# Four recurrent layers: the 64 low features of two sequences laid side by side on 128 partitions

**Profile.** One profiled execution on the slowest core, in us unless ns is written; L12 is line 12 of the kernel. 1 busy time (PEld: TensorE's weight loads), 2 busy tenths in 40 slices (PEclk: granted clock), 3 DMA queues, 4 the chain that ended last, 5 costly groups with the idle time before them and its releaser, 6 DMA issues.

```text
span 1746.8 us, 35220 instructions
## 1 busy us (share of the span) xinstructions
PE 1621.0 (93%) x10817; PEld 1272.4 (73%) x10817; DVE 1494.6 (86%) x3350; ACT 1131.1 (65%) x2491; POOL 806.5 (46%) x1356
## 2 busy tenths in 40 slices
PE   3699999999999999999999996899999999999995
PEld 2487888788888888888888884566666666666653
DVE  4699999999999999999999994678788878878864
ACT  2465566576666666666666661577777777777763
POOL 6666643323333323333333313555655565555542
PEclk9799999999999999999999997899999999999997
DMA  7121100000000000000000000000000000000000
GB/s 154 28 51 23 23 10 1 1 28 1 0 1 1 1 1 0 0 1 1 1 1 0 1 1 1 1 2 11 11 10 10 14 10 10 14 10 10 10 16 24
DMA packets 16393, 21.42 MB, mean 12 GB/s; under 512 B 2928, under 2 KB 13808, under 8 KB 16304
## 3 DMA queue, kind: packets, MB, share of 16 engines
q1 hardware_dynamic: 13232, 14.01, 2.5%
q0 software_dynamic: 3072, 6.30, 2.2%
HBM read 13.62 MB, written 6.29 MB: 11 GB/s over the span
## 4 chain that ended last, share of the span: by engine, by line
DVE 41%; PE 41%; issue 12%; ACT 2%; POOL 2%; DVEq 2%; DMA 0%; ACTq 0%; POOLq 0%
PE bank L730 5%; DVE hs_h L1223 5%; DVE uc_l L1192 5%; DVE xs L1174 4%; PE bank L687 4%; PE bank L701 4%; DVE stats L1150 4%; PE bank L714 3%; PE bank L673 3%; DVE x L1256 3%; PE bank L666 3%; DVE uc_h L1192 3%; PE bank L563 3%; PE bank L676 3%; PE bank L667 2%
## 5 line engine op out<-in xcount | busy, mean ns | idle before, releaser
L401 POOL TENSOR_TENSOR lnt<-mv,const 128x4 f32<-128x4 f32 x64 | 73.0, 1141 | 508.7 <-DVE mv L1165 508.6
L1002 ACT ACTIVATE probs<-bank 128x512 f32<-128x512 f32 x384 | 207.0, 591 | 132.1 <-PE bank L714 129.4
L1333 DVE TENSOR_REDUCE mx<-bank 128x2 f32<-128x512 f32 x384 | 246.0, 682 | 22.2 <-PE bank L701 20.9
L554 PE MATMUL bank<-ht,w_uv 128*128 128x512 f32 x576 | 173.9, 412 | 17.4 <-ACT sv_l L963 12.7
L714 PE MATMUL bank<-q_t,k_t 64*128 64x256 f32 x768 | 156.5, 351 | 8.5 <-ACT probs L1002 5.5
L1192 DVE SCALAR_TENSOR_TENSOR uc_l<-u_l,vec,uc_l 64x512 f32<-64x512 f32 x192 | 143.1, 745 | 8.5 <-ACT uc_l L902 3.1
L554 PEld LDWEIGHTS bank<-ht,w_uv 128*128 128x128 f32 x576 | 110.1, 196 | 48.6 <-issue 14.8
L1192 DVE SCALAR_TENSOR_TENSOR uc_h<-u_h,vec,uc_h 128x512 f32<-128x512 f32 x192 | 141.1, 735 | 3.7 <-ACT uc_h L905 3.7
L701 PE MATMUL bank<-k_t,q_t 64*128 64x256 f32 x768 | 136.1, 316 | 6.1 <-DVE mx L1333 2.6
L887 ACT ACTIVATE u_l<-bank,vec 64x512 f32<-64x512 f32 x64 | 43.9, 685 | 149.1 <-PE bank L554 149.1
L563 PE MATMUL bank<-ucr_h,w_z 128*128 128x512 f32 x320 | 132.3, 414 | 2.1 <-ACT ht L931 2.1
(11 more groups left out here) (170 smaller groups left out, 4602.5 us busy)
## 6 DMA issues: line engine op xcount, KB each, us to landing
out_dram<-y_out SPq DMA_DIRECT2D x32, 192.0 KB, 2.0
raw_uv<-w_uv_dram SPq DMA_DIRECT2D x4, 576.0 KB, 4.1
raw_z<-w_z_dram SPq DMA_DIRECT2D x4, 576.0 KB, 5.2
emb<-embedding_dram,idx POOLq DMA_INDIRECT x64, 3.7
q_t<-mx_t SPq DMA_DIRECT2D x64, 6.0 KB
w_o<-w_o_dram SPq DMA_DIRECT2D x1, 768.0 KB, 5.3
bo_row<-bout_dram SPq DMA_DIRECT2D x4, 96.0 KB, 5.8
w_qkv<-w_qkv_dram SPq DMA_DIRECT2D x1, 288.0 KB, 6.5
```

The costliest lines, as they stand in the source:

```text
L554: last = nc.tensor.matmul(out[:], w, r[:], start=(k == 0), stop=(k == len(passes) - 1))
L1002: last = act.activation(probs[:, (s + g // 2) % 2, g % 2, 2 * j * S:2 * (j + 1) * S], B_ST[j][:], ACT.Exp, scale=float(DH) ** -0.5)
L1333: last = nc.vector.tensor_reduce(mx[:, s, :, j * H // 2 + g], B_S[j][:].rearrange("p (t k) -> p t k", t=2), AX, ALU.max)
```

**Old kernel.**

| | before |
|---|---|
| median of 3 runs | 1760.36 us (1753.91 to 1764.37) |
| the profiled execution's own time | 1748.64 us |
| its span in the profile | 1746.8 us |
| TensorE (PE) busy | 1621.0 us, 93% |
| VectorE (DVE) busy | 1494.6 us, 86% |
| ScalarE (ACT) busy | 1131.1 us, 65% |
| GpSimd (POOL) busy | 806.5 us, 46% |
| mean granted TensorE clock | 0.97 |

**Computes.**

```python
def _block(x, g, bt, Wi, bi, cw, cb, wd, bd_, wB, bB_, wC, bC_, wo, bo):
    h = _layernorm(x, g, bt)
    uv = h @ Wi.T + bi
    u, v = (uv[..., :D], uv[..., D:])
    uc = _dwconv_causal(u, cw, cb)               # 4 taps
    delta = jax.nn.softplus(uc @ wd.T + bd_)
    Bm = uc @ wB.T + bB_
    Cm = uc @ wC.T + bC_
    y = _selective_scan(uc, delta, Bm, Cm)       # h = h*exp(-delta) + uc*Bm;  y = sum(h*Cm)
    y = y * jax.nn.sigmoid(v)
    return x + (y @ wo.T + bo)

x = embedding[tokens] + pos_enc[:S][None]
for l in range(L):                               # L = 4, D = 192
    x = _block(x, ...)
```

**Modification.** The low features of the two sequences lie one above the other on partitions 0 to 63 and 64 to 127, with 256 columns, instead of side by side on 64 partitions with 512 columns (`half(b)` is the half of sequence b). ScalarE, which reads the low part from a bank where it stands on 64 partitions, writes each sequence with its own instruction. VectorE's low taps, input, scan and product with C each run on 128 partitions by 256. The low B product is made into one bank for both sequences, with weights padded by zeros: ten passes of 256 columns instead of five of 512. The low output products and column sums take 64 rows each, from alternating halves. Besides, VectorE's statistics come before the taps, GpSimd's bias comes one step later and waits for the previous rests, the low gate is made before the high one with a semaphore of its own, and y's columns are spread over two banks.

```diff
-Z_H, Z_LC, B_L, B_H, C_H, Z_COLS = 0, 128, 256, 320, 448, 576
+Z_H, Z_LC, B_PAD, B_H, C_H, Z_COLS = 0, 128, 256, 448, 576, 704
+B_LOW = (B_PAD + 64, B_PAD)
...
-        sv_l = sa("sv_l", [P, 2, 2 * S])
+        sv_l = sa("sv_l", [P, 2, S])
...
+        def half(b):
+            return slice(b * LO, (b + 1) * LO)
...
                 wait(pool, xs_ready, n + 1)
+                wait(pool, uc_ready, n - 1)
...
-                bias_rows(at(1))
...
                 inverse_deviation(at(-1))
+                bias_rows(at(0))
...
+            def b_low_product(l, s, out):
+                for b in range(2):
+                    c, w_s, q = slice(B_LOW[b], B_LOW[b] + HI), l % 2, slice(b * S, (b + 1) * S)
+                    passes = ((w_z[:, w_s, 0, c], ucr_h), (w_z[:, w_s, 1, c], ucr_l), (w_z[:, w_s, 0, c], ucr_r),
+                              (w_z_rest[:, w_s, 0, c], ucr_h), (w_z_rest[:, w_s, 1, c], ucr_l))
+                    for k, (w, r) in enumerate(passes):
+                        last = nc.tensor.matmul(out[:, 0:S], w, r[:, s, q], start=(b == 0 and k == 0),
+                                                stop=(b == 1 and k == len(passes) - 1))
+                return last
...
                 wait(pe, ht_ready, n + 1)
-                wait(pe, sv_ready, n)
+                wait(pe, sv_l_ready, n)
                 uv_product(l, UV_L, B_UVL).then_inc(ul_done, 1)
...
+                wait(pe, sv_ready, n)
                 uv_product(l, UV_V, B_VH).then_inc(uv_done, 1)
...
                 for k in range(CT):
                     if k == 2:
                         wait(pe, dh_ready, ahead(n, 2))
-                    tk = slice(k * P, (k + 1) * P)
-                    o = B_O[k // 2][:, (k % 2) * D:(k % 2 + 1) * D]
-                    nc.tensor.matmul(o, sv_h[:, s, tk], w_o[:, l, 0, :], start=True, stop=False)
-                    nc.tensor.matmul(o, sv_l[:, s, tk], w_o[:, l, 1, :], start=False, stop=True)
+                    nc.tensor.matmul(out(k, False), sv_h[:, s, high(k)], w_o[:, l, 0, :], start=(k % 2 == 0), stop=False,
+                                     skip_group_check=True)
                 wait(pe, hc_step, 2 * (n + 1))
                 for k in range(CT):
-                    tk = slice(k * P, (k + 1) * P)
-                    o = B_O[1][:, 2 * D + k:2 * D + k + 1]
-                    nc.tensor.matmul(o, hc_h[:, tk], ones[:, 0:1], start=True, stop=False)
-                    last = nc.tensor.matmul(o, hc_l[:, tk], ones[:, 0:1], start=False, stop=True)
+                    nc.tensor.matmul(out(k, True), hc_h[:, high(k)], ones[:, 0:1], start=False, stop=False,
+                                     skip_group_check=True)
+                for k in (0, 2, 1, 3):
+                    nc.tensor.matmul(out(k, False), sv_l[half(k // 2), s, low(k)], w_o[half(k // 2), l, 1, :],
+                                     start=False, stop=True, skip_group_check=True)
+                for k in (0, 2, 1, 3):
+                    last = nc.tensor.matmul(out(k, True), hc_l[half(k // 2), low(k)], ones[half(k // 2), 0:1],
+                                            start=False, stop=True, skip_group_check=True)
                 last.then_inc(o_done, 1)
...
-                act.activation(dc_l[:, s], B_ZCL[0:LO, :].rearrange("p (b t) -> p b t", b=2), ACT.Sigmoid, scale=-1.0,
-                               bias=v(l, 1, V_BD)[0:LO])
+                for b in range(2):
+                    act.activation(dc_l[half(b), s], B_ZCL[0:LO, b * S:(b + 1) * S], ACT.Sigmoid, scale=-1.0,
+                                   bias=v(l, 1, V_BD)[0:LO])
...
-                act.activation(sv_h[:, s, :], B_VH[:], ACT.Sigmoid, bias=v(l, 0, V_BV))
-                act.activation(sv_l[0:LO, s, :], B_UVL[LO:P, :], ACT.Sigmoid,
-                               bias=v(l, 1, V_BV)[LO:P]).then_inc(sv_ready, 1)
+                for b in range(2):
+                    last = act.activation(sv_l[half(b), s, :], B_UVL[LO:P, b * S:(b + 1) * S], ACT.Sigmoid,
+                                          bias=v(l, 1, V_BV)[LO:P])
+                last.then_inc(sv_l_ready, 1)
+                act.activation(sv_h[:, s, :], B_VH[:], ACT.Sigmoid, bias=v(l, 0, V_BV)).then_inc(sv_ready, 1)
...
-                    nc.vector.tensor_tensor(ucr_l[LO:P, s, :], uc_l[:, s].rearrange("p b t -> p (b t)"),
-                                            ucr_l[0:LO, s, :].bitcast(F32), ALU.subtract)
+                    for b in range(2):
+                        q = slice(b * S, (b + 1) * S)
+                        nc.vector.tensor_tensor(ucr_l[half(1 - b), s, q], uc_l[half(b), s],
+                                                ucr_l[half(b), s, q].bitcast(F32), ALU.subtract)
...
-                for b in range(2):
-                    last = nc.vector.tensor_tensor_scan(out=hs_l[:, b, :], data0=dc_l[:, s, b, :], data1=inp_l[:, b, :],
-                                                        initial=0.0, op0=ALU.mult, op1=ALU.add)
-                last.then_inc(scan_step, 1)
+                nc.vector.tensor_tensor_scan(out=hs_l[:], data0=dc_l[:, s], data1=inp_l[:], initial=0.0,
+                                             op0=ALU.mult, op1=ALU.add).then_inc(scan_step, 1)
...
-                nc.vector.tensor_copy(ysb[:, s, :], B_O[1][:, 2 * D:2 * D + CT]).then_inc(y_copied, 1)
+                for b in range(2):
+                    last = nc.vector.tensor_copy(ysb[:, s, 2 * b:2 * b + 2], B_O[b][:, 2 * D:2 * D + 2])
+                last.then_inc(y_copied, 1)
...
+                rows_there(at(-1))
                 recurrence(at(4))
-                rows_there(at(-1))
-                other_taps(at(2), (0, 1))
                 statistics(at(-1))
                 statistics_there(at(-1))
-                other_taps(at(2), (2,))
+                other_taps(at(2), (0,))
                 variance(at(-1))
+                other_taps(at(2), (1, 2))
                 rest_of_rows(at(0))
+                save_y(at(4))
                 rest_of_uc(at(2), 1)
                 rest_of_uc(at(2), 0)
-                save_y(at(4))
                 residual(at(4))
```

More of the change, by code:

```diff
@@ L116, in build @@
         u_h = sa("u_h", [P, 2, S + 3])
-        u_l = sa("u_l", [LO, 2, S + 3])
+        u_l = sa("u_l", [P, S + 3])
         uc_h = sa("uc_h", [P, 2, 2, S])
-        uc_l = sa("uc_l", [LO, 2, 2, S])
+        uc_l = sa("uc_l", [P, 2, S])
         ucr_h = sa("ucr_h", [P, 2, 2 * S], F32R)
@@ L123, in build @@
         sv_h = sa("sv_h", [P, 2, 2 * S])
-        sv_l = sa("sv_l", [P, 2, 2 * S])
+        sv_l = sa("sv_l", [P, 2, S])
         dc_h = sa("dc_h", [P, 2, 2, S])
-        dc_l = sa("dc_l", [LO, 2, 2, S])
+        dc_l = sa("dc_l", [P, 2, S])
         inp_h = sa("inp_h", [P, 2, S])
-        inp_l = sa("inp_l", [LO, 2, S])
+        inp_l = sa("inp_l", [P, S])
         hs_h = sa("hs_h", [P, 2, S])
-        hs_l = sa("hs_l", [LO, 2, S])
-        cb_l = sa("cb_l", [LO, 2, 2, S])
+        hs_l = sa("hs_l", [P, S])
+        cb_l = sa("cb_l", [P, 2, S])
         hc_h = sa("hc_h", [P, 2 * S])
-        hc_l = sa("hc_l", [P, 2 * S])
+        hc_l = sa("hc_l", [P, S])
         ysb = sa("ysb", [P, 2, CT])
@@ L206, in build @@
         uc_ready = sem("uc_ready")
+        sv_l_ready = sem("sv_l_ready")
         sv_ready = sem("sv_ready")
@@ L385, in _ @@
                     pool.wait_ge(s_zero, 3)
[L386 to L389, removed]
             LN = 6
@@ L531, in _ @@
             pe.wait_ge(s_identr, 1)
-            pe.wait_ge(s_zero, 5)
             def means(l):
@@ L614, in rows, with out, high, low @@
                 wait(pe, tap_first_h, ahead(n, 3))
+                def out(k, y):
+                    return B_O[k // 2][:, 2 * D + k % 2:2 * D + k % 2 + 1] if y else (
+                        B_O[k // 2][:, (k % 2) * D:(k % 2 + 1) * D])
+                def high(k):
+                    return slice(k * P, (k + 1) * P)
+                def low(k):
+                    return slice((k % 2) * P, (k % 2 + 1) * P)
                 for k in range(CT):
@@ L635, in b_c @@
                 z_product(l, B_H, s, B_BH)
-                z_product(l, B_L, s, B_BL).then_inc(b_done, 1)
+                b_low_product(l, s, B_BL).then_inc(b_done, 1)
                 z_product(l, C_H, s, B_CH).then_inc(c_done, 1)
@@ L886, in save_u @@
                     wait(act, taps, 6 * n)
-                    act.activation(u_l[:, :, 3:3 + S], B_UVL[0:LO, :].rearrange("p (b t) -> p b t", b=2), ACT.Identity,
-                                   bias=v(l, 1, V_BU)[0:LO]).then_inc(u_saved, 1)
+                    for b in range(2):
+                        last = act.activation(u_l[half(b), 3:3 + S], B_UVL[0:LO, b * S:(b + 1) * S], ACT.Identity,
+                                              bias=v(l, 1, V_BU)[0:LO])
+                    last.then_inc(u_saved, 1)
                 else:
@@ L901, in first_tap @@
                     wait(act, inp_step, 2 * (n - 1))
```

(40 more changed lines are left out.)

**Outcome.** The kernel now needs 5.0% less time.

The median fell from 1760 to 1672.45 us (1670.43 to 1674.51, 4 runs): the ratio is 0.9501, with a 95% interval of 0.9485 to 0.9518.

A forecast was written before the change was run, and what follows sets the result against it. VectorE and TensorE were both taken as full, with TensorE setting the pace after the change; 0.48 + 0.24 - 0.12 + 0.1 = 0.7 us per item, times 64 items 45 us, gave 1715 us, range 1688 to 1745.

The forecast's parts named there:

- VectorE's relief is worth only what TensorE can follow: In the layers: VectorE loses 1.7 us of 15.1 per item, worth only TensorE's 0.15 us of idle time.
- the 64-row products overlap: Low output products on TensorE, alternating array halves: eight passes in about five slots, 0.48 us saved per item.
- The column sums: Low column products on TensorE, made in the same order: estimated at half the output products' saving, 0.24 us per item.
- ten half-wide B products cost 0.12 us more than five full ones: Low B product on TensorE: ten half-wide products instead of five cost some 0.12 us more per item.
- TensorE had 0.1 us of idle time per item to give back: TensorE in the layers: of 0.15 us idle per item, 0.1 us was counted as gain.
- The sum: TensorE's terms per item in the layers: 0.7 us saved, times 64 items 45 us.
- ScalarE's split operations add 1 us per item: Split low operations on ScalarE: about 1 us added to an engine that is a third idle.
- the early gate pays for part: Low gate made early on ScalarE: pays for part of the split operations' about 1 us; no size of its own.

**Why the forecast was right in its main mechanism and wrong in its size.**

**The main cause.** The change made the kernel 88 us faster, 1760 to 1672 us, because TensorE's step of one item shrank from 15.12 to 13.85 us, mainly by the overlap of the low output products and low column sums: with 64 rows each, from alternating halves of the array, they run two at a time, and the block that holds them fell from 4.37 to 3.43 us. A wait for VectorE in the transposes, just ahead of that block, gave 0.35 us more. With the same products ordered so that no neighbours use different halves, and the clock at full in the stretch read, the kernel took 1768.33 us, 0.8% slower than before the change, although VectorE kept its lighter work. That order costs more than the overlap gave, as its block takes 4.94 us; VectorE's lighter work with the products of the kernel before was not run, and would by the starts be worth the 0.35 us per item, 22 us over 64 items by estimate. VectorE's relief is the other condition: with the low scan and the low taps made twice on VectorE, and TensorE's products left as changed, the kernel took 1718.13 us, 46 us more than the change by the medians and 51 by the ratios to the kernel before. Both engines were full before, and neither relief gives the whole gain alone.

**That VectorE's relief is worth only what TensorE can follow: right.** VectorE's busy time fell from 1494.6 to 1362.7 us, 2.06 us per item where 1.7 were forecast, and the step by 1.27 us. With the halves kept apart VectorE was busy for 166.58 of 200 us and TensorE for all 200, and the time was 0.8% above that of before. After the change TensorE is busy for 200.00 of 200 us from 700 to 900 us. With the low scan made twice, 0.67 us more per item, the number of matmuls in that window, at the same clock, stayed as it was (1289 against 1290); the whole run took 1686.43 us, 14 more than the change, with a lower clock in other stretches.

**That the 64-row products overlap: right, with its terms too small.** The forecast had 0.48 us per item for the output products and 0.24 for the column sums, 0.72 in all; the whole block fell from 4.37 to 3.43 us, by 0.94. The output products fell from 2.67 us to 1.37 for the high part and 0.76 for the low one, by 0.54. The column sums were the mis-sized term: no row was read for them, and half of the output products' saving was put down. They fell from 1.70 us to 0.87 and 0.43, by 0.40; their low passes take 0.43 us, against 0.85 for half of the 1.70 us that all of them took. The Trainium skill's "TensorE: Matmul & The Clock Gate" (Part 3: Packing small matmuls) says that products placed in different tiles of the array run at the same time. The section "Why this matters for your kernels" of the same page of the Trainium skill says that a product with few rows, alone, takes as long as a full one. The traces agree: eight passes of 64 rows take 0.76 us in alternating halves, and four passes in one half take the same 0.76 us. Alone, such a pass takes 0.19 us, a little more than a full one (1.37 us for eight, 0.17 each).

**That ten half-wide B products cost 0.12 us more than five full ones: wrong, they cost 0.02.** Ten passes take 1.18 us; five of 512 columns take 1.16 in the neighbouring product. Each start follows the last by 0.12 us, although its weight load is shown as 0.19 us: loads run beside the products before them.

**That TensorE had 0.1 us of idle time per item to give back: wrong, and this step failed most.** It was read from the busy share, 198.13 of 200 us. But the ends of matmuls are modelled, and a modelled end covers a short wait. By starts, the twelve transposes took 1.33 us before and 0.98 after: they had waited for VectorE to empty the bank of C. The timeline marked only 0.17 us of that as idle time. Which of VectorE's changes took the wait away was not tested one by one. With the low scan made twice the transposes still took 0.98 us, so its halving was not needed for that; the shorter high scan and the new order of VectorE's work are among what is left.

**The sum.** Forecast: 0.48 + 0.24 - 0.12 + 0.1 = 0.7 us, 45 us over 64 items. Found: 0.54 + 0.40 - 0.02 + 0.35 = 1.27 us, 81 us, close to the 79 us between the spans and the 88 us between the medians. Every term was off to the same side, so they did not cancel; the idle time was off by 0.25 us, the column sums by 0.16, the B products by 0.10 and the output products by 0.06. The forecast names two lengths of an item, 15.4 and 15.1 us; the second is the one that the starts show from 700 to 900 us.

**That ScalarE's split operations add 1 us per item, off the path, and the early gate pays for part: right but for the size.** ScalarE's busy time rose from 1131.1 to 1241.7 us, 1.7 us per item, and its lines hold only a few per cent of the layers' chain. With the high gate first and one signal for both the kernel took 1685.64 us, 13 us more than the change by the medians and 18 by the ratios, with 9 us of uncertainty either way.

**What to carry to other kernels.**

When two engines are full, measure each one's step by the starts of its instructions over one whole period, stage by stage; the busy share of an engine with modelled ends hides short waits. Products with 64 rows pay off only where neighbours use different halves of the array: here the order of the very same products decided between 1672 and 1768 us. And relief on one engine is worth the distance to the next full one, no more, so look for both before pricing either.

**What the runs showed of the hardware.**

- **Order alone can lower the clock.** With the low products kept apart in blocks, 3.35 us of the step read held nothing but 64-row products and one-column sums. Behind them the granted clock of 711 to 714 us was 0.54 on average, the lower level (1.2 GHz) for most of that time, though the profile shows TensorE busy without a break. Spreading the same products among full ones brought the clock of 700 to 900 us from 0.91 back to 1.00, and the time from 1814.53 to 1768.33 us.
- **VectorE's high scan became faster without being touched.** Its mean from 500 to 900 us, before and after:

```profile
L1223 DVE TENSOR_TENSOR_SCAN hs_h<-dc_h,inp_h 128x256 f32<-128x256 f32 x52 | 41.3, 832 | 0.0
```
```profile
L1267 DVE TENSOR_TENSOR_SCAN hs_h<-dc_h,inp_h 128x256 f32<-128x256 f32 x56 | 35.3, 673 | 0.0
```

  Before, GpSimd's bias, an addition on 128 by 768, reached into the scans; after, it runs beside the residual additions:

```profile
706.33 1.84 POOL L423 TENSOR_TENSOR x<-x,bo_row 128x768 f32 x1
...
707.77 1.53 DVE L1223 TENSOR_TENSOR_SCAN hs_h<-dc_h,inp_h 128x256 f32<-128x256 f32 x2
```

  The trace of the kernel before holds both cases of the same instruction: of its 128 high scans, the 46 that began while the bias ran took 902 to 1273 ns (951 ns with 0.40 us shared, 1252 with 0.70), and the 82 others 653 to 677 ns, also where they ran beside other work of GpSimd. So the longer scans go with the bias. The bias was not moved alone, so what that gave of the 88 us is not shown. It is 0.32 us per item of VectorE's relief that the forecast did not see.
